# An eight-bit feed-forward stage: statistics first, rows scaled by ScalarE, products and second rounding interleaved

**Profile.** The page is one execution under the profiler, slowest core; times in us unless marked ns, Lnnn a source line. Parts: engine busy times, 40 slices in busy tenths (PEclk is TensorE's granted clock), DMA queues, the critical chain, the costliest instruction groups (busy, mean ns, idle before and its releaser), DMA issues. The chain is left out here.

```text
span 3102.1 us, 51792 instructions
## 1 busy us (share of the span) xinstructions
PE 2486.7 (80%) x16334; PEld 1843.2 (59%) x16335; DVE 2155.0 (69%) x4380; ACT 1552.9 (50%) x4327; POOL 972.6 (31%) x1308
## 2 busy tenths in 40 slices
PE   4888888866959999899435896999997689878385
PEld 3666666656946666566214774666664466656374
DVE  5999999961337777667686154888885489967344
ACT  6677777632227777655221143777774244444011
POOL 3454868644520000033104011111110133324553
PEclk8899999978979999999766697999998899998698
DMA  9300000006720000000000300000000000000356
GB/s 347 161 1 1 9 6 9 6 14 195 214 78 2 0 0 0 5 2 0 8 0 15 52 1 17 1 0 0 0 1 8 17 1 0 0 9 23 104 161 189
DMA packets 85404, 128.60 MB, mean 41 GB/s; under 512 B 30393, under 2 KB 53761, under 8 KB 81154
## 3 DMA queue, kind: packets, MB, share of 16 engines
q1 hardware_dynamic: 76034, 107.66, 11.1%
q0 software_dynamic: 9216, 19.02, 1.7%
HBM read 69.23 MB, written 57.41 MB: 41 GB/s over the span
## 5 line engine op out<-in xcount | busy, mean ns | idle before, releaser
L871 DVE TENSOR_TENSOR_SCAN s_state<-s_decay,s_state 128x4096 f32<-128x4096 f32 x32 | 278.0, 8688 | 1.6
L1717 ACT ACTIVATE s5a_prob<-s5a_scoreP,s5a_nmax 128x256 f32<-128x256 f32 x512 | 235.6, 475 | 67.8 <-DVE s5a_nmax L1891 66.8
L760 PE MATMUL s_ysumP<-s_state,ident 128*128 128x256 f32 x1024 | 258.3, 401 | 0.0
L608 ACT ACTIVATE s_decay<-s_delta,s_aneg 128x255 f32<-128x255 f32 x512 | 211.8, 495 | 51.7 <-POOL s_delta L438 51.5
L1717 ACT ACTIVATE s2s_prob<-s2s_scoreP,s2s_nmax 128x128 f32<-128x128 f32 (+1 forms) x512 | 208.7, 424 | 44.9 <-DVE s2s_nmax L1889 43.6
L760 PEld LDWEIGHTS s_ysumP<-s_state,ident 128*128 128x128 f32 x1024 | 203.2, 205 | 29.4
L3379 POOL DMA_INDIRECT parts<-m_y,m_to x160 | 153.6, 960 | 158.5 <-DVE m_y L3470 124.5
L1891 DVE TENSOR_REDUCE s5a_nmax<-s5a_scoreP 128x4 f32<-128x1024 f32 x128 | 156.7, 1224 | 46.1 <-PE s5a_scoreP L1812 42.3
L668 PE MATMUL s_bcP<-s_bc,s_sel 96*128 96x256 bf16 x768 | 133.3, 313 | 65.2 <-DVE s_state L881 45.6
L1889 DVE TENSOR_REDUCE s2s_nmax<-s2s_scoreP 128x2 f32<-128x256 f32 (+1 forms) x256 | 130.6, 552 | 63.3 <-PE s2s_scoreP L1807 59.4
L881 DVE TENSOR_TENSOR s_state<-s_state,s_bcP 128x1024 f32<-128x1024 f32 x128 | 149.8, 1217 | 21.8 <-PE s_bcP L668 20.0
(11 more groups left out here) (643 smaller groups left out, 6188.2 us busy)
## 6 DMA issues: line engine op xcount, KB each, us to landing
sorted<-blank SPq DMA_DIRECT2D x32, 1105.0 KB, 27.9
m_w<-in_m_w SPq DMA_DIRECT2D x120, 256.0 KB
m_xin<-sorted SPq DMA_DIRECT2D x80, 130.0 KB
m_back<-parts SPq DMA_DIRECT2D x32, 256.0 KB, 5.5
m_w<-in_m_w SPq DMA_DIRECT2D x40, 128.0 KB
s_mats<-s_scratch SPq DMA_DIRECT2D x4, 1024.0 KB, 13.3
parts<-m_y,m_to POOLq DMA_INDIRECT x160
out<-xres SPq DMA_DIRECT2D x8, 256.0 KB, 5.6
```

The lines of the kernel that those rows point to most:

```text
L608: ins = nc.scalar.activation(decay[c][:, n, 1:], delta[:, c, 1:], ACT.Exp, scale=aneg[:, c, n:n + 1])
L760: ins = nc.tensor.matmul(ysumP[:, c, :], ident[:], state[s][:, c, n, :], start=False, stop=(n == NS - 1))
L871: nc.vector.tensor_tensor_scan(cells, flat(decay[c]), cells, 0.0, ALU.mult, ALU.add).then_inc(S["scanned"], 1)
L1717: ins = nc.scalar.activation(prob[i][:, h, a:b], scoreP[i][:, h, a:b], ACT.Exp, bias=nmax[:, p % 4, h, r:r + 1], accum_out=den[s][:, r, 2 ...
```

**Starting point.**

| what | value |
|---|---|
| median of 3 runs | 3100.62 us (3095.09 to 3104.61) |
| time of the profiled execution | 3103.86 us |
| its span | 3102.1 us |
| mean granted TensorE clock | 0.888 |
| VectorE busy, of the span | 2155.0 us (69%) |
| ScalarE busy, of the span | 1552.9 us (50%) |
| VectorE busy from 1512 to 1662 us (stage3) | 109.03 us |
| ScalarE busy there | 23.94 us |
| TensorE busy there, granted clock | 32.98 us, 0.56 |
| VectorE busy from 1606 to 1661 us (second rounding to the end) | 38.58 us |

**Reference program.**

```python
def _act_fake_quant(x, clip_factor):
    scale = jax.nn.sigmoid(clip_factor) * jnp.max(jnp.abs(x)) / QMAX
    return jnp.clip(_ste_round(x / scale), -QMAX - 1.0, QMAX) * scale

def _weight_fake_quant(w):
    scale = jnp.max(jnp.abs(w), axis=1, keepdims=True) / QMAX
    return jnp.clip(_ste_round(w / scale), -QMAX - 1.0, QMAX) * scale
```

```python
xq = _act_fake_quant(x, clip_x[0])
gate = jnp.einsum('bsh,ih->bsi', xq, _weight_fake_quant(w_gate))
up = jnp.einsum('bsh,ih->bsi', xq, _weight_fake_quant(w_up))
h = _act_fake_quant(jax.nn.silu(gate) * up, clip_down[0])
return jnp.einsum('bsi,hi->bsh', h, _weight_fake_quant(w_down))
...
x = x + _L0_ffn_ref(_layernorm(x, axis=-1), L0_ffn_clip_x, L0_ffn_clip_down, L0_ffn_w_gate, L0_ffn_w_up, L0_ffn_w_down)
```

**Change tried.** All statistics are taken at the stage's start, ahead of the weights, in four groups of eight tiles. GpSimd turns each group's variance into a root and a shift, and ScalarE writes the normalised rows as scale times row plus shift. VectorE takes the maximum of `xn` in four parts, then clips and rounds it in four parts. The turned rows get room for all tiles, and TensorE and ScalarE take each turn of products as soon as that turn's rows are turned. The maxima of `hid` are taken turn by turn behind the elementwise products, one turn late. In the last phase ScalarE subtracts the rounding constant and writes `hq`; VectorE rounds turn t + 1 before it adds turn t. All loops are written out in straight line.

```diff
@@ -2465,6 +2465,8 @@
     NC = len(MC)
     G = 4
     N = NT // G
...
@@ -2485,10 +2487,17 @@
         ones = sc.sb("ones", [P, P])
         diag = sc.sb("diag", [P, P])
         wdrow = sc.sb("wdrow", [P, C])
-        norm = Norm(sc, "n_", G)
+        stat = sc.sb("stat", [P, NT, 8])
+        var = sc.sb("var", [P, NT])
+        nmean = sc.sb("nmean", [P, NT])
+        power = sc.sb("power", [P, Q])
+        rstd = sc.sb("rstd", [P, NT])
+        shift = sc.sb("shift", [P, NT])
+        cell = sc.sb("cell", [P, 2])
         xn = sc.sb("xn", [P, NT, C])
-        xq = sc.sb("xq", [P, 2 * G, C], BF16)
+        xq = sc.sb("xq", [P, NT, C], BF16)
         xqT = sc.sb("xqT", [P, NT * P], BF16)
+        xmaxs = sc.sb("xmaxs", [P, NQ])
         xmax = sc.sb("xmax", [P, 1])
         xall = sc.sb("xall", [P, 1])
         scale = sc.sb("scale", [P, 2])
...
-        def pairs(eng):
-            for j in turns(eng, N // 2):
-                for s in range(2):
-                    yield 2 * j + s, s
-
         def rows(buf, t, n=G):
-            return buf[:, n * t:n * t + n, :] if isinstance(t, int) else buf[:, bass.ds(t * n, n), :]
-
-        def row(buf, t, g):
-            i = t * G + g
-            return buf[:, i, :] if isinstance(i, int) else buf[:, bass.ds(i, 1), :]
+            return buf[:, n * t:n * t + n, :]
 
         def cols(ap, t):
-            return ap[..., t * W:t * W + W] if isinstance(t, int) else ap[..., bass.ds(t * W, W)]
-
-        xqs = [xq[:, s * G:s * G + G, :] for s in range(2)]
+            return ap[..., t * W:t * W + W]
+
         LOADS = 6
 
         @block.sync
@@ -2544,9 +2543,16 @@
 
             pool.memset(wgu[:, :, 2, :], 1.0).then_inc(S["filled"], 1)
             pool.memset(ones[:], 1.0).then_inc(S["filled"], 1)
-            norm.setup(pool)
-            for t in turns(pool, N):
-                norm.root(nc, pool, t)
+            pool.memset(cell[:], 0.0).then_inc(S["flattened"], 1)
+            pool.memset(power[:], -0.5).then_inc(S["flattened"], 1)
+            pool.memset(hmaxs[:], 0.0).then_inc(S["flattened"], 1)
+            pool.wait_ge(S["flattened"], 3)
+            for q in range(NQ):
+                mine = slice(q * Q, q * Q + Q)
+                pool.wait_ge(S["means"], 2 * q + 2)
+                nc.gpsimd.tensor_tensor(rstd[:, mine], var[:, mine], power[:], ALU.pow).then_inc(S["rstd_ready"], 1)
+                pool.wait_ge(S["rstd_ready"], q + 1)
+                nc.gpsimd.tensor_tensor(shift[:, mine], nmean[:, mine], rstd[:, mine], ALU.mult).then_inc(S["shifts"], 1)
             pool.wait_ge(S["xmax_ready"], 1)
             nc.gpsimd.partition_all_reduce(xall[:], xmax[:], P, bass.bass_isa.ReduceOp.max).then_inc(S["xall_ready"], 1)
             pool.wait_ge(S["hmax_ready"], 1)
@@ -2555,6 +2561,12 @@
         @block.scalar
         def _(ac):
             nc.scalar.activation(ident16[:], ident[:], ACT.Copy).then_inc(S["id16"], 1)
+            for q in range(NQ):
+                ac.wait_ge(S["shifts"], q + 1)
+                for i in range(q * Q, q * Q + Q):
+                    ins = nc.scalar.activation(xn[:, i, :], xres[:, i, :], ACT.Identity, bias=shift[:, i:i + 1],
+                                               scale=rstd[:, i:i + 1])
+                ins.then_inc(S["xn_ready"], 1)
             ac.wait_ge(S["loaded"], 16 * LOADS)
             nc.scalar.activation(sig[:], clip[:], ACT.Sigmoid).then_inc(S["sig_ready"], 1)
             ac.wait_ge(S["w_turned"], 1)
@@ -2566,15 +2578,26 @@
             ins.then_inc(S["wT"], 1)
             ac.wait_ge(S["wdrow_turned"], 1)
             nc.scalar.activation(wdrow[:], upP[:, 0, 0:C], ACT.Copy).then_inc(S["wdrow_ready"], 1)
-            for t, s in pairs(ac):
+
+            def turn_in(t):
                 ac.wait_ge(S["turned"], t + 1)
-                nc.scalar.activation(cols(xqT[:], t), turnP[s][:, 0:W], ACT.Copy).then_inc(S["xqT_ready"], 1)
-            for t in turns(ac, N):
+                nc.scalar.activation(cols(xqT[:], t), turnP[t % 2][:, 0:W], ACT.Copy).then_inc(S["xqT_ready"], 1)
+
+            turn_in(0)
+            for t in range(N):
+                if t + 1 < N:
+                    turn_in(t + 1)
                 for c, m in enumerate(MC):
                     ac.wait_ge(S["gate"], t * NC + c + 1)
                     wait(ac, S["hid_ready"], (t - 1) * NC + c + 1)
                     nc.scalar.activation(silu[0:m, c, :], gateP[0:m, c, :], ACT.Silu, scale=guscale[0:m, c:c + 1]
                                          ).then_inc(S["silu_ready"], 1)
+            for t in range(N):
+                ac.wait_ge(S["quant"], t + 1)
+                wait(ac, S["out"], t - 1)
+                for c, m in enumerate(MC):
+                    ins = nc.scalar.activation(hq[t % 2][0:m, c, :], cols(hid[0:m, c, :], t), ACT.Copy, bias=-ROUND)
+                ins.then_inc(S["hq_ready"], 1)
 
         @block.tensor
         def _(pe):
@@ -2590,15 +2613,20 @@
             pe.wait_ge(S["diag_ready"], 1)
             nc.tensor.matmul(upP[:, 0, 0:C], ones[:], diag[:], start=True, stop=True).then_inc(S["wdrow_turned"], 1)
             pe.wait_ge(S["wT"], 2)
-            for t, s in pairs(pe):
+
+            def turn(t):
                 pe.wait_ge(S["xq_ready"], t + 1)
                 wait(pe, S["xqT_ready"], t - 1)
                 for g in range(G):
-                    ins = nc.tensor.transpose(turnP[s][:, g * P:(g + 1) * P], xqs[s][:, g, :], ident16[:])
+                    ins = nc.tensor.transpose(turnP[t % 2][:, g * P:(g + 1) * P], xq[:, t * G + g, :], ident16[:])
                 ins.then_inc(S["turned"], 1)
-            pe.wait_ge(S["xqT_ready"], N)
+
+            turn(0)
             pe.wait_ge(S["wdrow_ready"], 1)
-            for t in turns(pe, N):
+            for t in range(N):
+                if t + 1 < N:
+                    turn(t + 1)
+                pe.wait_ge(S["xqT_ready"], t + 1)
                 for c, m in enumerate(MC):
                     wait(pe, S["silu_ready"], (t - 1) * NC + c + 1)
                     nc.tensor.matmul(gateP[0:m, c, :], wguT[:, 0, c, 0:m], cols(xqT[:], t), start=True, stop=True
@@ -2606,7 +2634,8 @@
                     wait(pe, S["hid_ready"], (t - 1) * NC + c + 1)
                     nc.tensor.matmul(upP[0:m, c, :], wguT[:, 1, c, 0:m], cols(xqT[:], t), start=True, stop=True
                                      ).then_inc(S["up"], 1)
-            for t, s in pairs(pe):
+            for t in range(N):
+                s = t % 2
                 pe.wait_ge(S["hq_ready"], t + 1)
...
@@ -2619,7 +2648,18 @@
         def _(ve):
             st = Steps(ve, S["step"])
             st.begin(0)
-            bc = lambda ap, shape: ap.to_broadcast(shape)
+            ve.wait_ge(S["flattened"], 3)
+            for q in range(NQ):
+                mine = slice(q * Q, q * Q + Q)
+                st.hold(cell)
+                for i in range(q * Q, q * Q + Q):
+                    st.done(nc.vector.bn_stats(stat[:, i, 0:6], xres[:, i, :]))
+                st.hold(cell)
+                for i in range(q * Q, q * Q + Q):
+                    st.done(nc.vector.bn_aggr(stat[:, i, 6:8], stat[:, i, 0:6]))
+                st.sync()
+                nc.vector.tensor_scalar(var[:, mine], stat[:, mine, 7], EPS, None, ALU.add).then_inc(S["means"], 1)
+                nc.vector.tensor_scalar(nmean[:, mine], stat[:, mine, 6], -1.0, None, ALU.mult).then_inc(S["means"], 1)
             ve.wait_ge(S["loaded"], 16 * LOADS)
             ve.wait_ge(S["filled"], 2)
 
@@ -2642,13 +2682,12 @@
             st.sync()
             nc.vector.tensor_scalar(diag[:], ident[:], wscale[:, 2 * NC:], None, ALU.mult).then_inc(S["diag_ready"], 1)
 
-            for t in turns(ve, N):
-                st.begin(t)
-                norm.rows(nc, ve, st, t, lambda g: row(xres, t, g), lambda g: row(xn, t, g))
-            st.begin(N)
+            for q in range(NQ):
+                ve.wait_ge(S["xn_ready"], q + 1)
+                st.done(nc.vector.tensor_reduce(xmaxs[:, q:q + 1], rows(xn, q, Q), mybir.AxisListType.XY, ALU.max,
+                                                apply_absolute_value=True))
             st.sync()
-            nc.vector.tensor_reduce(xmax[:], xn[:], mybir.AxisListType.XY, ALU.max, apply_absolute_value=True
-                                    ).then_inc(S["xmax_ready"], 1)
+            nc.vector.tensor_reduce(xmax[:], xmaxs[:], AX_X, ALU.max).then_inc(S["xmax_ready"], 1)
 
             def scales(k, everywhere):
 
@@ -2659,50 +2698,61 @@
             ve.wait_ge(S["sig_ready"], 1)
             scales(0, xall)
             st.do(nc.vector.tensor_scalar(guscale[:], wscale[:, 0:2 * NC], scale[:, 0:1], None, ALU.mult))
-            st.do(nc.vector.tensor_scalar(xn[:], xn[:], inv[:, 0:1], QMAX, ALU.mult, ALU.min))
-            st.do(nc.vector.tensor_scalar(xn[:], xn[:], -QMAX - 1.0, ROUND, ALU.max, ALU.add))
-            for t, s in pairs(ve):
-                wait(ve, S["turned"], t - 1)
```

(77 more changed lines are left out.)

**Outcome.** The edit saved 1.5% of the run time.

With the change the kernel takes 3048.70 us (median of 4 runs, 3043.68 to 3064.36), beside 3097.86 us before (median of 4 runs, 3092.00 to 3104.61). The ratio is 0.9849 with a 95% interval of 0.9827 to 0.9872: about 1.5% faster.

What follows compares the result with a forecast made beforehand. The prediction took VectorE, with its waits, to order the eight-bit feed-forward stage; 28 us gained in the first half and 20.7 in the second sum to 48.7 off, giving 3053 us, 8 in 10 between 3042 and 3067.

Steps and rivals of the forecast that it cites:

- That VectorE orders the stage, and that what the stage loses the kernel loses: Eight-bit feed-forward stage, about 150 us: VectorE sets its length, TensorE does not; later stages start at a barrier behind it.
- Statistics inside the wait for the weights, scaling by ScalarE beside VectorE: First half: four groups, about 3.0 us each, 12 in all, run inside the 6.5 us weight wait; ScalarE scales beside them.
- waiting for the root of each turn: First half before the change: each of eight statistics turns (4.05 us) held 1.2 us of VectorE waiting for GpSimd.
- Maximum of `xn` in four parts 4.9 us, its last reduction and the scales 1.3, clipping and rounding 8.6: First half after the weights: partial maxima end at 1535.2, reduction and scales at 1536.5, then 8.6 us of clipping and rounding.
- First products of TensorE passing beneath VectorE's rounding: First half: turning, copies and first products pass beneath clipping and rounding; hidden products start near 1545, not 1574.7.
- Hidden products and the maxima of `hid`: End of first half: 16.7 us plus 13.1 of maxima, with 21 more instructions, take 31.5; maximum complete near 1576.5, not 1604.6.
- The last phase from the first rounding of `hid` on: Second half: eight turns of 3.9 us, 1.2 of filling and 2.1 of draining make 34.5 us, not 55.2; 20.7 gained.
- Sum: 48.7 us off: Whole stage, and so the kernel: 28 us gained in the first half and 20.7 in the second.
- straight-line code may add a few us: Whole stage: writing loops out in straight line may cost a few us.
- The way to the other side, a lower granted clock of TensorE behind the stage: Behind the stage: two more TensorE-bound slices at 0.6, not 0.9, cost 26 us each, kernel about 3104; slower 0.01.

**Why the prediction was right, and where its sizes were off.**

The cause, outright: the stage was bound by VectorE, by its work and by its waits. The change took 33.8 us of idle time and 20.0 us of work off that one engine. The stage fell from 148.90 to 95.13 us and the kernel from 3097.86 to 3048.70.

The first half, up to the last step of the maximum of `hid`, gave 30.9 us. From the stage's start to the maximum of `xn` it is 16.5 us, before 43.2: 26.8 us. From the first clipping to the first hidden product (VectorE's instruction that makes `hid`) it is 8.75 us, before 13.5: 4.7 us. About 0.6 us is lost again to the split maxima. The second half gave 22.9 us.

Single parts were put back or taken out, one in each run. With every turn of the last phase added before the next was rounded, the stage took 118.84 us and the kernel 3070.11 us, 21 us above the changed kernel's 3048.70; that order is the largest of the pieces that were put back.

- **That VectorE orders the stage, and that what the stage loses the kernel loses: right.** With the 32 rows scaled by VectorE again the stage took 103.98 us, 8.9 more, about 32 times 0.28. Not every piece counts in full. The subtraction of the rounding constant, put back on VectorE, is 9.0 us of work, but the stage took 101.63 us, only 6.5 more: VectorE's waits at the two ends of the last phase shrank from 2.9 to 0.2 us.
- **Statistics inside the wait for the weights, scaling by ScalarE beside VectorE: right, with one size off.** The forecast had about 3.0 us for a group of eight tiles; the trace has 2.65, four groups in 10.6 us instead of 12. They are longer than the wait of 6.5 us and filled 4.9 of it; the sum counted them in full. The pieces had been read from turns of four tiles, whose fixed hand-overs do not double. That waiting for the root of each turn (1.21 us, eight times, 9.7 in all) is gone was not tried by itself. But with the statistics put behind the weight work, the four groups still ran in 10.7 us (1528.67 to 1539.36) without a wait for GpSimd, so this gain does not come from their place.
- **What hides ScalarE's scaling was not weighed.** The forecast only said that ScalarE scales beside VectorE. A row takes it 0.39 us and all 12.4 us, more than VectorE's 8.9 for the same rows. The last row is ready at 1532.49 us, about 2 us before the last partial maximum begins. With the statistics put behind the weight work the stage took 103.42 us, and 3.1 of the 8.3 us lost were VectorE waiting for ScalarE. So the forecast was right here with 2 us to spare that it had not counted. The Trainium skill, ScalarE: Activation LUTs, section "What ACT_TABLE_LOAD costs", puts a scale or a bias that is one value per partition at about 93 ns each on top of 186 ns and 0.833 ns an element, and lets neighbours overlap by 93 ns. For 128 elements with both, an estimate from that page is 479 ns, and 386 from one start to the next; this trace agrees, with 478 ns mean and 12.42/32 = 388 ns.
- **Maximum of `xn` in four parts 4.9 us, its last reduction and the scales 1.3, clipping and rounding 8.6: right.** They measured 4.6, 1.4 and 8.75. The Trainium skill, VectorE: DVE Perf Modes, section "The perf-mode tier table", has `tensor_reduce` in the plain mode only while `tensor_scalar` on fp32 in SBUF runs at double rate; by that rule splitting the maximum saves nothing and only clipping is cheap. The trace agrees: 4.42 us for the maximum of 4096 elements a partition, 2.35 us for clipping them.
- **First products of TensorE passing beneath VectorE's rounding: right.** The first hidden product starts with no wait 0.67 us behind the start of the last rounding rows, 31.3 us after the stage's start (the forecast had 32, 1545 less 1513). With all products held until every group was turned the stage took 98.86 us: this piece is worth 3.7 us.
- **Hidden products and the maxima of `hid`, forecast at 31.5 us: they took 30.2.** A turn is 3.75 us; the extra for 21 more instructions was put too high. Taking these maxima turn by turn gave nothing: with all products first and all maxima behind them it was 29.95 us before (1574.67 to 1604.62).
- **The last phase from the first rounding of `hid` on, forecast at 34.5 us: it took 32.3, the same mechanism with a turn mis-sized.** The turn was forecast at 3.9 us and is 3.64; the old turns had been read as 6.8 to 7.3 us and ran from 6.5 to 7.4. VectorE's wait ahead of the first addition took 0.94 us and not 1.2, that ahead of the last 1.93 and not 2.1. The forecast took over the gap of 0.16 us between product and addition that the loops had; in straight line it is 0.04. The order matters more than the forecast's wording let see. From the scale of `hid` to the stage's end, the subtraction on ScalarE without the new order took 56.75 us, against 53.04 with neither (in straight line), 39.31 with the order alone and 33.04 with both.
- **Sum: 48.7 us off forecast for the stage, 53.8 measured there.** 2.8 us of the difference lie in the first half (0.7 of them because the forecast let its own stage start at 1513 us and the old one at 1512.3), 2.2 in the second. The medians differ by 49.2 us, close to the sum, but part of that is luck: the rest of the kernel, the same in every run, varied by 10 to 13 us on each side of the stage. That straight-line code may add a few us missed, in sign too, as far as the kernel before shows: with only the loops of this stage written out in the kernel before, the stage took 144.83 us, 4.1 less.
- **The way to the other side, a lower granted clock of TensorE behind the stage: it did not happen.** The clock behind the stage was 0.90, before 0.89, and that part of the profile was 1432.28 us, before 1440.92.

**What to carry to other kernels.**

When one engine orders a stage, list its waits by what ends them, and look for work of the same engine that depends on nothing yet: here statistics in front of a weight load, and the next turn's rounding in front of the current turn's addition. Move work to an idle engine only together with an order that hides the new hand-over. Moving the subtraction from VectorE to ScalarE, three instructions a turn, cost 3.7 us in the old order and gave 6.3 in the new one, and a slower engine did the row scaling for free because other work lay in front of its consumer. Judge such a change by the stage's own length in several profiles, since the rest of this 3100 us kernel moved by 10 to 13 us on each side of the stage, more than most of the single pieces.

**What the runs showed of the hardware.**

- TensorE's granted clock fell in the hidden products and it cost nothing. Before, VectorE made them without a pause from 1574.67 to 1591.40 us, at a mean granted clock of 0.95; now its maxima lie between them and the mean is 0.70 (1545.87 to 1576.02). The clock was at 1.00, the level of 2.4 GHz, from 1551.4 to 1561.5 us, and at 0.50, that of 1.2 GHz, from 1561.8 to 1569.7. In the two turns ahead of that fall TensorE worked for about 2 us and waited 1.6 and 1.8 us for VectorE. The timeline of TensorE after shows the same product at the higher and the lower level:

```profile
1559.91 0.39 PE L2635 MATMUL s_upP<-s_xqT,s_wguT 128*128 128x512 bf16 x1 [1.80 <-DVE s_hid L2718]
...
1567.41 0.61 PE L2635 MATMUL s_upP<-s_xqT,s_wguT 128*128 128x512 bf16 x1 [1.01 <-DVE s_hid L2718]
```

  VectorE's turn was 3.75 us at the first (1555.36 to 1559.11) and 3.76 at the second (1562.86 to 1566.62).
- ScalarE's table load took 1.28 us, and the function behind it started 1.30 us after the load had (1532.50 to 1533.80, and 1540.93 to 1542.23): no further pause is seen. In the changed kernel the second load runs beneath VectorE's rounding; before, VectorE stood idle during it (1572.58 to 1573.87).
- GpSimd's power of 128x8 took 1.64 us, of 128x4 1.01 us: it grew by 0.16 us per element of the row. Fewer, wider calls therefore saved little of GpSimd's own time (6.6 us in four calls, 8.1 in eight). VectorE's waiting went because it takes the next group's statistics meanwhile: they begin at 1517.87 us, the power at 1518.11.
